# Softmax sums and softmax product earlier in the odd steps of a local transformer's hand-written order

## The chip, the cores and the metric

The kernel runs on one core of a Trainium2 chip. The metric is device time in microseconds of one execution. The core has five instruction queues that run beside each other and meet only at semaphores: TensorE (PE in the rows; its weight loads are PEld), VectorE (DVE), ScalarE (ACT), GpSimd (POOL) and SyncE (SP), which here only starts DMAs.

## The reference, cut to what matters

Eight blocks in a row update an activation x of 4 sequences x 512 tokens x 128 channels. The change touches the sixth, a local transformer of six layers, which takes most of the time:

```
for i in range(DEPTH):                                  # 6 layers
    x = attn_layer(shift_tokens(x), Wqkv[i], ...) + x
    x = ffn_layer(shift_tokens(x), ln_g[i], ...) + x

# attn_layer: 16 heads of 64; windows of 32 queries that see 64 keys
q, k = l2norm(q) * q_scale, l2norm(k) * k_scale
q = q * cos * scale + rotate_half(q) * sin * scale       # and k likewise with 1 / scale
sim = einsum('bhwie,bhwje->bhwij', bq, bk2) * 8          # masked
attn = softmax(sim, -1)
out = einsum('bhwij,bhwje->bhwie', attn, bv2)

# ffn_layer
xn = (x - mean) / sqrt(var + 1e-5) * g + b
a, gate = split(xn @ W1 + b1)
return a * gelu(gate) @ W2 + b2
```

## The kernel before

The class `LocalTransformer` (some 1,600 us of the profiled execution) writes the order of every queue out by hand. Work is cut into 12 half-layers `hl` (a layer for two of the four sequences). A half-layer has 4 units `u` of 128 tokens of both sequences, and a unit has two steps `g`, one for two of its four windows each; so a half-layer has 8 steps `w = g % 8`, and there are 96 steps. Odd steps (`half == 1`, w = 1, 3, 5, 7) are the ones that the change touches.

Each step is a software pipeline. In step g the queues do the scores and the softmax of step g, the rotary projection ("rotate", four pieces of 512 columns: two for the queries, two for the keys) for step g + 3, the scaling to unit length ("unit") and the transposes ("by feature") for step g + 2, and what follows the softmax of step g - 1 (turning the probabilities, weighing the values). A half-layer's feed-forward part runs "beside" the attention of the next half-layer: the tables `BESIDE_DVE`, `BESIDE_PE` and so on say in which step and slot. On VectorE, step w = 1 has the layer norm's statistics (`v_stats`, slot 0) and its rows (`v_norm`, slot 1); w = 3 and w = 5 have the gated hidden layer (`v_gate`, slot 0) of one sequence each; w = 7 has nothing. Half-layer 0 has none of it, since nothing precedes it.

The names and lines that the steps of the prediction touch, by engine:

- VectorE. `v_scores`: maxima (L2518) and their subtraction (L2523). `v_rotate`: two products (L2463 and L2468; L2468 raises `rotated_half`) and, behind the second and the fourth piece, sums of squares (L2475, `square_sums`). `v_unit`: the queries' scaling (L2508, `q_unit`). `v_normalise`: it waits for the exponentials (`exped`), sums them (L2532) and inverts the sums (L2535, `inverses`). `v_stats` (L2558, L2561), `v_norm` (L2579, `mlp_rows`), `v_gate` (L2592).
- GpSimd. `p_rotate` adds the two products (L2937); `p_unit` scales the keys (L2944); `p_soft` waits for `inverses` and multiplies the exponentials by them (L2950, `soft`).
- ScalarE. Squares of the rotation's pieces (L2749; the third waits for the `square_sums` of the first two), the exponentials (L2796), copies of the values (L2759) and of the transposes (L2770), the token shift (L2820), a first guess of the layer norm's root (L2789), the turned layer-norm rows (L2829).
- TensorE. Rotate (L2168), values (L2177), by feature (L2189), scores (L2205, L2212), turning the probabilities (L2227, it waits for `soft`), weighing (L2250), the shift (L2285, L2286), turning the layer-norm rows (L2295, it waits for four of the eight `mlp_rows` at a time), up (L2316) and down (L2330).

PSUM has 8 banks and every TensorE piece has a fixed one; TensorE waits until the last reader of that bank has finished. Where the prediction speaks of a bank: `TURN_P, WEIGH, PROJECT, TURN_X, SHIFT, TURN = (6, 4), (4, 6), 6, (1, 5), 7, (1, 4)`, `FEATURE, VALUES = (7, 3, 1, 0), (3, 1, 6, 6)`, and `UP = (7, 3, 5, 5, 7, 4)`.

TensorE's order in step w = 1, past the weighing: values 1, rotate 2, by feature 0, values 2, by feature 1, rotate 3, turn 0 (L2295), values 3, turn 1 (L2295), by feature 2 and 3, and then, as the first of step w = 2, the turning of the probabilities (L2227). The wait in question on VectorE is

```
def v_normalise(self, e, g):
    ...
    e.wait_ge(*s.at("exped", g + 1))
```

Of the kernel before, what the change touches and what calls it, by code (L numbers as in the profile page):

```python
# [290 lines left out]
def after(e, ends):  # L291
    for sem, value in ends:
        e.wait_ge(sem, value)


class Prologue:
# [52 lines left out]
    def gpsimd(self, e):  # L349
        K = self.K  # L350
        e.memset(K.onesf, 1.0).then_inc(K.s["first_cleared"], 1)
        e.memset(K.xT[:, :, 0:32], 0.0).then_inc(K.s["first_cleared"], 1)
        e.memset(K.xT[:, :, 32 + S:34 + S], 0.0).then_inc(K.s["first_cleared"], 1)
        e.memset(K.zeros, 0.0).then_inc(K.s["first_cleared"], 1)
        for i, guard in enumerate((-1e-24, 64.0 / 9 * 1e-24, 64.0 / 9 * 1e-5)):
            e.memset(K.guards[:, i:i + 1], guard).then_inc(K.s["first_cleared"], 1)

    def vector(self, e):
        K = self.K
        e.memset(K.ones3, 1.0).then_inc(K.s["ones"], 1)  # L360
        e.wait_ge(K.s["tau"], 16)
        e.tensor_scalar(K.tauB, K.tauB, SCALE8, None, ALU.mult).then_inc(K.s["tau_scaled"], 1)
# [1559 lines left out]
class LocalTransformer:  # L1922
# [414 lines left out]
    def vector(self, e):  # L2337
        K, s = self.K, self.s
        after(e, self.before)
        for _ in self.x_centre_steps(e, 1):  # L2340
            pass
        self.extra = iter(())
        self.mlp_root = self.unit_root = 0
        for i in range(4):
            self.v_rotate(e, 0, i)
        for r in range(2):
            self.v_rotate(e, r + 1, 0)
            self.v_unit(e, r)
            for i in range(1, 4):
                self.v_rotate(e, r + 1, i)  # L2350
        for g in range(self.NG + 1):
            u, half = divmod(g, 2)
            hl, w = divmod(g, 8)
            this, last, turned, placed = g < self.NG, g >= 1, g + 3 < self.NG, g + 2 < self.NG
            if half == 0:
                if this:
                    self.v_beside(e, hl, w, 0)
                if last:
                    self.v_turned_p(e, g - 1)
                if this:  # L2360
                    self.v_scores(e, g, 0)
                    self.v_scores(e, g, 1)
                if turned:
                    self.v_rotate(e, g + 3, 0)
                if placed:
                    self.v_unit(e, g + 2)
                if turned:
                    self.v_rotate(e, g + 3, 1)
                if this:
                    self.v_normalise(e, g)  # L2370
                if turned:
                    self.v_rotate(e, g + 3, 2)
                if last:
                    self.v_project(e, u - 1)
                if turned:
                    self.v_rotate(e, g + 3, 3)
            else:
                if this:
                    self.v_scores(e, g, 0)
                if last:  # L2380
                    self.v_turned_p(e, g - 1)
                if this:
                    self.v_scores(e, g, 1)
                if turned:
                    self.v_rotate(e, g + 3, 0)
                if placed:
                    self.v_unit(e, g + 2)
                if this:
                    self.v_beside(e, hl, w, 0)
                if turned:  # L2390
                    self.v_rotate(e, g + 3, 1)
                if this:
                    self.v_beside(e, hl, w, 1)
                    self.v_normalise(e, g)
                if turned:
                    self.v_rotate(e, g + 3, 2)
                if this:
                    self.v_beside(e, hl, w, 2)
                if turned:
                    self.v_rotate(e, g + 3, 3)  # L2400
        f = self.NF - 1
        self.v_stats(e, f)
        self.v_norm(e, f)
        self.next.v_start(e)
        self.next.v_prepare(e, 0, s.at("kept_added", 1), s.at("mlp_turned", 2 * self.NF))
        self.next.fill(99)
        self.v_gate(e, f, 0)
        self.next.v_spread(e)
        self.v_gate(e, f, 1)
        e.wait_ge(*s.at("kept_added", 2))  # L2410
        for bb in range(2):
            self.v_down(e, f, bb)
# [432 lines left out]
    def gpsimd(self, e):  # L2845
        K, s = self.K, self.s
        e.wait_ge(*self.window.s.at("gate", 2))
        e.memset(K.xT[:, 0:2, 32:33], 0.0).then_inc(s("cleared"), 1)
        after(e, self.before)
        self.p_tables(e, 0)  # L2850
        e.memset(K.xT[:, 2:4, 32:33], 0.0).then_inc(s("cleared"), 1)
        e.memset(self.VS, 0.0).then_inc(s("cleared"), 1)
        for hidden in self.hT:
            e.memset(hidden[:, 2, :], 1.0).then_inc(s("cleared"), 1)
        for i in range(4):
            self.p_rotate(e, 0, i)
        for r in range(2):
            self.p_rotate(e, r + 1, 0)
            self.p_unit(e, r)
            for i in range(1, 4):  # L2860
                self.p_rotate(e, r + 1, i)
        self.p_pad(e, 0)
        for g in range(self.NG + 1):
            u, half = divmod(g, 2)
            hl, w = divmod(g, 8)
            this, turned, placed = g < self.NG, g + 3 < self.NG, g + 2 < self.NG
            if half == 0:
                if turned:
                    self.p_rotate(e, g + 3, 0)
                if placed:  # L2870
                    self.p_unit(e, g + 2)
                if turned:
                    self.p_rotate(e, g + 3, 1)
                if this:
                    self.p_soft(e, g)
                if turned:
                    self.p_rotate(e, g + 3, 2)
                if this:
                    self.p_beside(e, hl, w, 0)
                if turned:  # L2880
                    self.p_rotate(e, g + 3, 3)
                if this:
                    self.p_beside(e, hl, w, 1)
            else:
                if turned:
                    self.p_rotate(e, g + 3, 0)
                if placed:
                    self.p_unit(e, g + 2)
                if turned:
                    self.p_rotate(e, g + 3, 1)  # L2890
                if this:
                    self.p_soft(e, g)
                if turned:
                    self.p_rotate(e, g + 3, 2)
                    self.p_rotate(e, g + 3, 3)
                if placed:
                    self.p_pad(e, u + 1)
        self.p_rows(e, 0)
        self.p_kept(e, self.NF - 1)
        e.wait_ge(*s.at("shift_mm", self.NF))  # L2900
        e.wait_ge(*s.at("mlp_kept", self.NF))
        self.p_rows(e, 1)
        e.wait_ge(*s.at("projected", self.NU))
        self.next.p_start(e)
# [307 lines left out]
```

## Time and profile before

| | |
|---|---|
| three runs | 2454.34, 2461.9, 2462.45 us; median 2461.9 us |
| profiled execution, first to last instruction | 2453.9 us |
| lowest of the runs less that span | 0.4 us |
| mean granted TensorE clock of that execution | 0.960 of full speed |
| busy share of that span | PE 92%, PEld 63%, DVE 76%, ACT 53%, POOL 47% |

The profile gives the span of one execution, and no other time of it; what lies around the span is small, since the lowest run is only 0.4 us longer. A busy share is an average over eight different blocks, so the prediction reads the local transformer by its steps. In the rows, a time in square brackets is how long the engine stood idle before that instruction, and behind the arrow stands what ended the idle time. Times are us from the start of the span: a row of the timeline has the start, the duration, the engine, the line, the operation and how many were merged. A row of the windows has a stretch, its length, the busy us and in brackets the instructions of PE, PEld, DVE, ACT and POOL, the granted TensorE clock as a share of full speed, the DMA share and GB/s.

### The profile page before, as it was taken

The numbers are of one execution on the slowest core, as the hardware profiler recorded it, in microseconds if no ns is written. First come the engines' busy times: TensorE is split into PE (matmuls) and PEld (weight loads), VectorE is DVE, ScalarE is ACT, GpSimd is POOL, SyncE is SP. The second block draws the span as 40 slices with busy tenths as digits, with TensorE's granted clock in tenths as the row PEclk, the third lists the DMA queues.
The fourth block names the chain that finished last, engine by engine and source line by source line (L and its number), as shares of the span: only waits on it lengthen the run. The fifth ranks groups of instructions, "written<-read, shape, count | busy, mean of one in ns | idle before, by whom it ended". The sixth has DMA issues, their size and how long they took to land.

```text
span 2453.9 us, 83619 instructions
## 1 busy us (share of the span) xinstructions
PE 2258.2 (92%) x36334; PEld 1535.8 (63%) x36430; DVE 1855.3 (76%) x4185; ACT 1294.0 (53%) x2400; POOL 1156.2 (47%) x856
## 2 busy tenths in 40 slices
PE   8999897878999999999999999999999999879985
PEld 4568553445666666766766666767667676645564
DVE  6732577779988889798988888897989888546612
ACT  3523253355666656666566666566665665325331
POOL 1036300046666556665656656665656655300064
PEclk8989898999999999999999999999999999879898
DMA  9012100010101211021111111121111110220012
GB/s 300 31 29 41 56 2 1 1 31 20 46 24 37 68 45 33 20 68 37 41 37 31 57 45 33 37 68 28 33 37 33 36 42 20 53 88 2 20 37 77
DMA packets 63736, 106.92 MB, mean 44 GB/s; under 512 B 11700, under 2 KB 48831, under 8 KB 56844
## 3 DMA queue, kind: packets, MB, share of 16 engines
q1 hardware_dynamic: 57626, 93.00, 13.4%
q0 software_dynamic: 4736, 8.29, 1.6%
q8 instruction: 288, 4.72, 0.8%
q14 instruction: 76, 0.62, 0.1%
q10 hardware_dynamic: 1010, 0.29, 0.1%
HBM read 42.55 MB, written 13.24 MB: 23 GB/s over the span
## 4 chain that ended last, share of the span: by engine, by line
PE 63%; DVE 12%; POOL 11%; issue 9%; ACT 3%; DMA 1%; POOLq 0%; SPq 0%; ACTq 0%; DVEq 0%
PE ps L2168 10%; PE ps L2271 6%; PE ps L2250 5%; POOL mem L2937 5%; PE ps L2212 4%; PE ps L2189 4%; PE ps L2177 4%; PE ps L2227 3%; POOL mem L2950 3%; PE ps L2330 3%; PE ps L2316 3%; PE ps L2307 2%; PE ps L1181 2%; PE ps L1662 2%; POOL mem L2944 2%
## 5 line engine op out<-in xcount | busy, mean ns | idle before, releaser
L2937 POOL TENSOR_TENSOR mem<-mem 128x512 f32<-128x512 f32 x384 | 571.6, 1496 | 547.9 <-DVE mem L2468 544.6
L2168 PE MATMUL ps<-mem 128*128 128x512 f32 x768 | 379.8, 606 | 9.5 <-DVE mem L2468 4.2
L2770 ACT ACTIVATE mem<-ps 128x512 f32<-128x512 f32 x384 | 221.4, 604 | 156.4 <-PE ps L2189 155.9
L2749 ACT ACTIVATE mem<-ps 128x512 f32<-128x512 f32 x384 | 220.7, 597 | 142.7 <-PE ps L2168 112.1
L2463 DVE TENSOR_TENSOR mem<-ps,mem 128x512 f32<-128x512 f32 x384 | 258.3, 673 | 12.7 <-ACT mem L2749 12.7
L2468 DVE TENSOR_TENSOR mem<-ps,mem 128x512 f32<-128x512 f32 x384 | 260.7, 679 | 0.0
L2189 PEld LDWEIGHTS ps<-mem 128*128 128x128 f32 x1536 | 182.4, 141 | 115.2 <-issue 95.2
L2250 PEld LDWEIGHTS ps<-mem 64*64 64x64 f32 x12288 | 192.8, 136 | 80.3 <-issue 78.4
L2475 DVE TENSOR_REDUCE mem<-mem 128x16 f32<-128x1024 f32 x192 | 231.7, 1207 | 0.0
L2950 POOL TENSOR_TENSOR mem<-mem 128x1024 f32<-128x1024 f32 x96 | 182.5, 1902 | 98.1 <-DVE mem L2535 98.1
L2189 PE MATMUL ps<-mem 128*128 128x128 f32 x1536 | 211.0, 273 | 5.9 <-DVE mem L2508 3.1
L2250 PE MATMUL ps<-mem 64*64 64x32 f32 x12288 | 204.7, 221 | 10.2 <-issue 7.6
L2518 DVE TENSOR_REDUCE mem<-ps 128x8 f32<-128x512 f32 x192 | 131.4, 685 | 101.4 <-PE ps L2212 101.4
L2177 PE MATMUL ps<-mem 128*128 128x512 f32 x384 | 202.2, 608 | 2.7 <-DVE mem L2523 1.0
L2168 PEld LDWEIGHTS ps<-mem 128*128 128x128 f32 x768 | 130.6, 190 | 114.9 <-issue 90.3
L2944 POOL TENSOR_TENSOR mem<-mem 128x1024 f32<-128x1024 f32 x96 | 182.3, 1899 | 11.5 <-DVE mem L2508 11.5
L2271 PE MATMUL ps<-mem 128*128 128x128 f32 x1536 | 184.6, 279 | 2.5 <-ACT mem L2812 2.5
L2271 PEld LDWEIGHTS ps<-mem 128*128 128x128 f32 x1536 | 181.2, 196 | 8.4 <-issue 5.7
L2212 PEld LDWEIGHTS ps<-mem 64*32 64x32 f32 x12288 | 128.0, 105 | 47.6 <-issue 47.6
L840 ACT ACTIVATE mem<-ps,mem 77x512 f32<-77x512 f32 x192 | 116.5, 679 | 70.4 <-PE ps L584 70.4
L1226 POOL DMA_INDIRECT mem<-x,mem x74 | 74.5, 1007 | 163.0 <-DVE mem L1075 141.1
L2212 PE MATMUL ps<-mem 64*32 64x64 f32 x12288 | 144.7, 226 | 5.6 <-issue 5.6
(307 smaller groups left out, 4135.1 us busy)
## 6 DMA issues: line engine op xcount, KB each, us to landing
mem<-mem SPq DMA_DIRECT2D x48, 768.0 KB, 5.8
mem<-in_Wqkv SPq DMA_DIRECT2D x6, 1536.0 KB, 6.6
mem<-mem SPq DMA_DIRECT2D x36, 256.0 KB, 3.5
y<-mem SPq DMA_DIRECT2D x8, 512.0 KB, 6.0
mem<-in_W12T SPq DMA_DIRECT2D x8, 512.0 KB, 7.7
mem<-y SPq DMA_DIRECT2D x16, 256.0 KB, 4.8
mem<-in_L3W SPq DMA_DIRECT2D x16, 256.0 KB, 5.6
mem<-in_L2Wo SPq DMA_DIRECT2D x6, 512.0 KB, 6.9
```

What stands on the lines that cost most here:

```text
L2168: e.matmul(self.K.ps[:, o, :], self.columns(u, bb), self.K.l2[l % 2]["Wqkv"][:, 512 * i:512 * i + 512], start=True, stop=True, skip_group_ ...
L2177: e.matmul(self.K.ps[:, k, :], self.columns(u, bb), self.K.l2[l % 2]["Wqkv"][:, 2048 + 512 * j:2560 + 512 * j], start=True, stop=True, ski ...
L2189: last = e.transpose(ps[:, o, 128 * c:128 * c + 128], self.T1[r % 2][k][:, h:h + 128], self.K.ident)
L2212: last = e.matmul(ps[row:row + 32, banks[odd], at:at + 64], self.qT[ur][64 * hp:64 * hp + 64, bb, c, 32 * wn:32 * wn + 32], self.kT[ur][64 ...
L2250: last = e.matmul(ps[64 * hp:64 * hp + 64, banks[wi], at:at + 32], src[keys, bb, 128 * c + 64 * hp:128 * c + 64 * hp + 64], self.PT[keys, ...
L2271: last = e.matmul(ps[:, k, 128 * bb:128 * bb + 128], self.oT[:, c, bb, :], self.K.l2[l % 2]["Wo"][:, c, :], start=c == 0, stop=c == 7, ski ...
L2463: e.tensor_tensor(h3(t1)[:, hh], src, bc(self.CT[:, t4, k, :], 1, 8), ALU.mult)
L2468: e.tensor_tensor(view(self.T2[:, 512 * j:512 * j + 512], "p (h a c) -> p h a c", h=8, a=2), swapped, bc(view(self.SN[:, t4, k, :], "p (a ...
L2475: e.tensor_reduce(self.ss[bb][:, H * k:H * k + H], h3(self.SQ), AX.X, ALU.add).then_inc(s("square_sums"), 1)
L2937: e.tensor_tensor(t1[:, cols], t1[:, cols], self.T2[:, cols], ALU.add).then_inc(s("rotated"), 1)
L2944: e.tensor_tensor(h3(self.T1[z][1]), h3(self.T1[z][1]), bc(self.sr[z][:, H:2 * H], 2, 64), ALU.mult).then_inc(s("k_unit"), 1)
L2950: e.tensor_tensor(p, p, bc(self.sms[g % 2], 2, 64), ALU.mult).then_inc(self.s("soft"), 1)
```

## The change

In the odd steps, VectorE takes `v_normalise` directly behind `v_unit`, ahead of what runs beside in slot 0, of rotate 1, and of what runs beside in slot 1. GpSimd takes `p_soft` ahead of the second piece of the rotation. No instruction is added or removed, and the even steps stay as they were.

```
@@ vector, odd steps @@
                 if placed:
                     self.v_unit(e, g + 2)
                 if this:
+                    self.v_normalise(e, g)
                     self.v_beside(e, hl, w, 0)
                 if turned:
                     self.v_rotate(e, g + 3, 1)
                 if this:
                     self.v_beside(e, hl, w, 1)
-                    self.v_normalise(e, g)
                 if turned:
                     self.v_rotate(e, g + 3, 2)
@@ gpsimd, odd steps @@
                 if placed:
                     self.p_unit(e, g + 2)
+                if this:
+                    self.p_soft(e, g)
                 if turned:
                     self.p_rotate(e, g + 3, 1)
-                if this:
-                    self.p_soft(e, g)
-                if turned:
                     self.p_rotate(e, g + 3, 2)
                     self.p_rotate(e, g + 3, 3)
```

VectorE's queue in step w = 1 of a half-layer with a feed-forward part beside it, from the queries' scaling (L2508) on, before (L2483 to L2492 refine the layer norm's root):

```order
L2508 TENSOR_TENSOR mem<-mem 128x1024
L2558 BN_STATS mem<-mem 128x6 x8
L2561 BN_AGGR mem<-mem 128x2 x8
L2463 TENSOR_TENSOR mem<-ps,mem 128x512
L2483 SCALAR_TENSOR_TENSOR mem<-mem 128x8
L2468 TENSOR_TENSOR mem<-ps,mem 128x512
L2486 SCALAR_TENSOR_TENSOR mem<-mem 128x8
L2475 TENSOR_REDUCE mem<-mem 128x16
L2489 SCALAR_TENSOR_TENSOR mem<-mem 128x8
L2492 SCALAR_TENSOR_TENSOR mem<-mem 128x8
L2579 TENSOR_SCALAR mem<-mem 128x128 x8
L2532 TENSOR_REDUCE mem<-mem 128x16
```

The same stretch of VectorE's queue with the change:

```order
L2508 TENSOR_TENSOR mem<-mem 128x1024
L2532 TENSOR_REDUCE mem<-mem 128x16
L2535 RECIPROCAL mem<-mem 128x16
L2558 BN_STATS mem<-mem 128x6 x8
L2561 BN_AGGR mem<-mem 128x2 x8
L2463 TENSOR_TENSOR mem<-ps,mem 128x512
L2483 SCALAR_TENSOR_TENSOR mem<-mem 128x8
L2468 TENSOR_TENSOR mem<-ps,mem 128x512
L2486 SCALAR_TENSOR_TENSOR mem<-mem 128x8
L2475 TENSOR_REDUCE mem<-mem 128x16
L2489 SCALAR_TENSOR_TENSOR mem<-mem 128x8
L2492 SCALAR_TENSOR_TENSOR mem<-mem 128x8
```

The sums and their inversion (L2532, L2535) now stand ahead of the statistics (L2558), so everything down to the layer-norm rows (L2579) waits behind them, and behind the exponentials for which they wait.

GpSimd's queue from the first piece of the rotation of an odd step to that step's last instruction (a copy of keys, L2960), before:

```order
L2937 TENSOR_TENSOR mem<-mem 128x512
L2944 TENSOR_TENSOR mem<-mem 128x1024
L2937 TENSOR_TENSOR mem<-mem 128x512
L2950 TENSOR_TENSOR mem<-mem 128x1024
L2937 TENSOR_TENSOR mem<-mem 128x512 x2
L2960 COPY mem<-mem 128x16x32
```

The same step with the change, where every line number of `p_rotate`, `p_unit`, `p_soft` and `p_pad` is lower by one:

```order
L2936 TENSOR_TENSOR mem<-mem 128x512
L2943 TENSOR_TENSOR mem<-mem 128x1024
L2949 TENSOR_TENSOR mem<-mem 128x1024
L2936 TENSOR_TENSOR mem<-mem 128x512 x3
L2959 COPY mem<-mem 128x16x32
```

The softmax product (L2950, now L2949) moved ahead of the rotation's second piece, directly behind the keys' scaling.

## Rows read from the trace of the kernel before

**Rows 1.** The page, part 4: the chain that ended last, by engine.

```profile
PE 63%; DVE 12%; POOL 11%; issue 9%; ACT 3%; DMA 1%; POOLq 0%; SPq 0%; ACTq 0%; DVEq 0%
```

**Rows 2.** Windows: one half-layer.

```profile
1355.00:1490.00 135.00, 130.38 (x2577) 91.89 (x2573) 117.05 (x217) 83.69 (x155) 79.90 (x54) 1.00 0.17 48
```

**Rows 3.** Waits: engine, line waited for: us in total, times, longest us.

```profile
PE ps L2227 <- POOL mem L2950: 27.6, 25, 1.8
PE ps L2295 <- DVE mem L2579: 18.5, 12, 5.5
```

**Rows 4.** Timeline of TensorE, w = 1 of half-layers 6 and 11.

```profile
1368.00 0.66 PE L2295 MATMUL ps<-mem 128*128 128x128 f32 x4 [0.97 <-DVE mem L2579]
1372.42 1.09 PE L2227 MATMUL ps<-mem 128*128 128x128 f32 x8 [1.59 <-POOL mem L2950]
...
2045.27 1.09 PE L2227 MATMUL ps<-mem 128*128 128x128 f32 x8 [1.59 <-POOL mem L2950]
```

**Rows 5.** Timeline of VectorE, w = 1 of half-layer 6.

```profile
1360.37 1.21 DVE L2508 TENSOR_TENSOR mem<-mem 128x1024 f32<-128x1024 f32 x1
1361.50 1.64 DVE L2558 BATCH_NORM_STATS2 mem<-mem 128x6 f32<-128x128 f32 x8
...
1366.83 2.14 DVE L2579 TENSOR_SCALAR mem<-mem 128x128 f32<-128x128 f32 x8
1368.88 1.21 DVE L2532 TENSOR_REDUCE mem<-mem 128x16 f32<-128x1024 f32 x1
...
1370.30 0.63 DVE L2463 TENSOR_TENSOR mem<-ps,mem 128x512 f32<-128x512 f32 x1
```

**Rows 6.** Timeline of ScalarE, w = 1 of half-layer 6.

```profile
1360.42 0.60 ACT L2820 ACTIVATE mem<-ps 128x512 f32<-128x512 f32 x1 [2.69 <-PE ps L2286]
...
1361.87 1.07 ACT L2796 ACTIVATE mem<-mem 128x1024 f32<-128x1024 f32 x1
...
1370.92 0.77 ACT L2829 ACTIVATE mem<-ps,mem 128x512 f32<-128x512 f32 x1
```

**Rows 7.** Windows: a stretch right behind an idle TensorE; columns as in rows 2.

```profile
531.97:535.38 3.41, 3.04 (x8) 1.91 (x9) 2.69 (x5) 2.08 (x5) 2.20 (x3) 0.50 0.00 0
...
2108.93:2112.34 3.41, 3.41 (x5) 1.21 (x4) 0.75 (x1) 0.71 (x2) 0.00 (x0) 0.50 0.02 5
```

**Rows 8.** Timeline of TensorE: idle stretches, and one operation at either clock.

```profile
518.73 2.23 PE L2168 MATMUL ps<-mem 128*128 128x512 f32 x4 [2.16 <-DVE mem L2468]
...
530.50 1.09 PE L2189 MATMUL ps<-mem 128*128 128x128 f32 x8 [2.63 <-DVE mem L2508]
...
1299.67 1.02 PE L2177 MATMUL ps<-mem 128*128 128x512 f32 x2
...
2109.79 1.91 PE L2177 MATMUL ps<-mem 128*128 128x512 f32 x2
```

**Rows 9.** Timelines of four engines, w = 7 of half-layer 4.

```profile
1196.03 1.06 ACT L2796 ACTIVATE mem<-mem 128x1024 f32<-128x1024 f32 x1
1196.43 1.22 DVE L2508 TENSOR_TENSOR mem<-mem 128x1024 f32<-128x1024 f32 x1
1198.74 1.90 POOL L2944 TENSOR_TENSOR mem<-mem 128x1024 f32<-128x1024 f32 x1
1198.77 1.21 DVE L2475 TENSOR_REDUCE mem<-mem 128x16 f32<-128x1024 f32 x1
1200.84 1.25 ACT L2749 ACTIVATE mem<-ps 128x512 f32<-128x512 f32 x2
1202.46 0.61 ACT L2759 ACTIVATE mem<-ps 128x512 f32<-128x512 f32 x1
1203.79 1.09 PE L2227 MATMUL ps<-mem 128*128 128x128 f32 x8 [0.60 <-POOL mem L2950]
```

**Rows 10.** Timelines of VectorE and TensorE, w = 5 of half-layer 5.

```profile
1299.49 1.41 DVE L2592 SCALAR_TENSOR_TENSOR mem<-ps,mem 128x512 f32<-128x512 f32 x2
1302.24 0.60 PE L2189 MATMUL ps<-mem 128*128 128x128 f32 x4
```

More of the change, by code:

```diff
@@ L2388, in vector @@
                 if this:
+                    self.v_normalise(e, g)
                     self.v_beside(e, hl, w, 0)
@@ L2393, in vector @@
                     self.v_beside(e, hl, w, 1)
-                    self.v_normalise(e, g)
                 if turned:
@@ L2888, in gpsimd @@
                     self.p_unit(e, g + 2)
-                if turned:
-                    self.p_rotate(e, g + 3, 1)
                 if this:
@@ L2893, in gpsimd @@
                 if turned:
+                    self.p_rotate(e, g + 3, 1)
                     self.p_rotate(e, g + 3, 2)
```

## The prediction

> **What bounds the kernel now.** The chain that ended last comes first: 63% of the span lies on TensorE, 12% on VectorE and 11% on GpSimd [rows 1]. Then one half-layer of the local transformer alone: TensorE is busy 130.38 of 135.00 us at full clock (1.00), VectorE 117.05, GpSimd 79.90 [rows 2]. So in this block TensorE sets the pace, and an earlier result of another engine is worth only the TensorE idle time that it removes. The waits give that idle time: 27.6 us in 25 waits before the turning of the probabilities (L2227) on the softmax product of GpSimd, and 18.5 us in 12 waits before the turning of the layer-norm rows (L2295) on VectorE [rows 3]. The change aims at the first of the two, and the second is what it can lengthen. The 25 waits fall in odd steps only: 11 of 1.6 us in w = 1, from half-layer 1 to half-layer 11 [rows 4], 0.60 us as in w = 7 [rows 9] in 13 plain steps (w = 7, and w = 1, 3, 5 of half-layer 0, which has nothing beside it), and the longest, 1.8 us, in the last step, which has nothing left to be moved. In w = 3 and w = 5 there is none.
>
> **Step w = 1, with the layer norm beside it (11 times).** Before, the queries' scaling ends at 1360.37 + 1.21 = 1361.58 and the statistics start with it, at 1361.50 [rows 5]. The exponentials run only from 1361.87 to 1362.94, since ScalarE has the token shift ahead of them and waited 2.69 us for that [rows 6]. The old place of the sums, at 1368.88, never met this. The new place does: the sums cannot start before about 1363.00 (end of the exponentials, with an estimated 0.06 for the semaphore). From the start of the sums to the next instruction behind the inversion it is 1370.30 - 1368.88 = 1.42 us [rows 5], so the statistics start at 1364.42, and are 2.92 us late: 1.50 of waiting and 1.42 of work that stood behind them before. Queued behind the wait on VectorE are the statistics, the root, rotate 1 and the layer-norm rows (L2579), each of which follows from the one before, so the rows are 2.92 us late too. ScalarE, which guesses the root between them, is held for the same time in its own queue. TensorE waits for those rows: L2295 goes from 1368.00 to 1370.92, and its idle time there from 0.97 to 3.89 us [rows 4]. What is won: GpSimd has the softmax product done well before, so the 1.59 us at L2227 go. TensorE's balance is 2.92 - 1.59 = 1.33 us lost. There is one thing more: the second half of L2227 writes bank 4, whose reader is ScalarE's copy of the second turned block (L2829). It ended at 1371.69 [rows 6] and would end at 1374.61, when TensorE, 1.33 us late, would like to be in that bank at about 1374.3 (the middle of the 1.09 us from 1372.42, plus 1.33). That is 0 to 0.45 us more, depending on how fast TensorE gets there. I take 1.5 us a step: 11 x 1.5 = 16.5 us.
>
> **TensorE's clock.** 3.89 us is a longer idle stretch than TensorE has anywhere else in this block's steady part. After 2.16 us idle at 518.73 the clock stayed; after 2.63 us idle ahead of L2189 at 530.50 it stood at 0.50, that is 1.2 instead of 2.4 GHz, for 3.41 us, and likewise at 2108.93 [rows 7, 8]. The idle times of 0.97 and 1.59 us in w = 1 left it at 1.00 [rows 2, 4]. A pair of L2177 takes 1.91 us at the low level against 1.02 [rows 8]. A low stretch of 3.41 us on a busy TensorE does half its work, so it costs 1.7 us. Bounds: nothing, if the clock stays, and 3.4 us for two such stretches. 3.89 is nearer to the 2.63 that was enough, and above it, so I take one fall in each step: 11 x 1.7 = 18.7 us.
>
> The Trainium skill, "TensorE: Matmul & The Clock Gate", section "HAM oscillation — how this bites in real kernels", tells of a loop whose waits between bursts of matmuls return the clock to its low level in every round, so that each burst starts slow; that is the sum above. [...]
>
> **Plain odd steps (14).** Here the exponentials end at 1197.09, before the scaling's 1197.65 [rows 9], so the sums wait for nothing, and GpSimd can do the softmax product directly behind the keys' scaling, from 1200.64 instead of about 1201.85. That would remove the 0.60 us. But rotate 1 and its sums of squares (L2475) stand 1.42 us later, so they end at 1201.40 instead of 1199.98; ScalarE's third square, which waits for them, starts at about 1201.45 instead of 1200.84 [rows 9]; and its queue behind it, with the copy of the last values (L2759) which frees bank 6 for L2227, moves from an end of 1203.07 to about 1203.5. So L2227 can start at about 1203.57 instead of 1203.79: 0.22 us won in 13 of them (in one the wait is nothing as it is), -2.9 us. Bounds: nothing, and all 0.6, 8.2 us.
>
> **Steps w = 3 and w = 5 (22).** The sums come ahead of the gated hidden layer, and the exponentials are there. In w = 5 the gates start at 1300.91 instead of 1299.49, so the second ends at 1302.32 (1.41 us for two) [rows 10]. It is the reader of bank 7, which "by feature 0" (L2189) wants at 1302.24 [rows 10]: with a semaphore and a weight load it starts about 0.2 to 0.25 us late. In w = 3 the reader of bank 7 is the first gate and is in time. TensorE has no other idle time there to win. I take 11 x 0.23 = +2.5 us; bounds 0 and 3.
>
> **Sum.** 16.5 + 18.7 - 2.9 + 2.5 = 34.8 us. On the profiled execution's span that is 2453.9 + 35 = 2489 us. The median of the runs is 8 us above that execution; on the median it is 2461.9 + 35 = 2497 us, which I forecast.
>
> **The rivals.**
> - The waits are as above but the clock stays up, or falls rarely. [...] Against: rows 7 and 8. The 18.7 us go: about 2478 us, from 2468 (with all 8.2 us of the plain steps and nothing of banks 4 and 7) to 2484.
> - Faster. The idle time at L2227 that the change can reach goes, 27.6 - 1.8 = 25.8 us, and none comes at L2295: 2436 us. It turns on how late the layer-norm rows are in w = 1. Late by 1.59 us, a step is even; I read 2.92. If the exponentials were ready when the scaling ends, the rows would be 1.42 us late and the idle time 2.4 us, under the stretch that brought the clock down, so 11 x 0.17 us and 2.9 to 8.2 us of the plain steps are won, 2452 to 2457 us; the whole 2436 needs rows that are late for nobody. What could shorten the wait is a TensorE that comes into w = 1 earlier against VectorE, and the plain steps give it some 0.2 us of the 1.5.
> - No change. The lost time is absorbed, because something later in the round waits for neither engine. Against: VectorE itself waits for TensorE's scores in nearly every step, since it has 18 us less work in a half-layer [rows 2]. About 2462 us, from 2456 to 2468.
>
> **How the numbers follow.** The forecast has a chance of 0.60, and its own range is 2478 to 2512 us (per step 1.33 to 1.8 without the clock, a fall in most or in all steps at 0.9 to 2.3 us). The clock that stays has 0.18, no change or a little won 0.14, clearly faster 0.08. To hold the time 8 times in 10 the range takes the first two and a little of the third: 2466 to 2512 us. A difference of under 0.5% (12 us) is about what cannot be told from no change here. Slower by more than that: 0.60 and most of the second rival, 0.73; within: 0.19; faster: 0.08.
>
> **What would show it.** In w = 1: VectorE idle about 1.4 us before L2532, released by the exponentials (L2796); the idle time before L2295 at 3.9 us, and none, or a few tenths, before L2227; the granted clock at 0.50 for a few us behind it, 11 times. In w = 7: L2227 with a few tenths of idle time left, no longer put down to GpSimd but to the copies of ScalarE. In w = 5: a short idle time before the first L2189. The half-layer grows from 135 us to about 138. The prediction is wrong if L2532 starts in w = 1 with no wait, if the idle time before L2295 stays under 2 us, or if the clock holds at 1.00 from half-layer 1 on.

## The result, and the profile after

The changed kernel takes 2486.82 us (median of 4 runs, 2480.3 to 2496.24) against 2462.18 us before (4 runs, 2454.34 to 2469.53). The ratio on record is 1.0123 with a 95% interval of 1.0098 to 1.0149, so the change costs 24 to 37 us. (The quotient of the two medians is 1.0100; here and below the ratio on record is used, with its interval.) The profiled execution has a span of 2486.8 us, 32.9 more than before. A second measurement (below, `after_again`) gave 1.0135 (1.0104 to 1.0165).

The page, part 4, of the kernel after (the chain that ended last, by engine) answers to [rows 1]:

```profile
PE 67%; DVE 18%; issue 6%; ACT 5%; POOL 1%; DMA 1%; SPq 0%; POOLq 0%; ACTq 0%; DVEq 0%
```

GpSimd has left the chain (11% to 1%), as was meant, and VectorE has come into it (12% to 18%). The waits of TensorE and VectorE in the kernel after (total, times, longest) say where, and answer to [rows 3]:

```profile
PE ps L2295 <- DVE mem L2579: 47.2, 12, 5.5
PE ps L2227 <- ACT mem L2759: 6.6, 14, 0.8
PE ps L2227 <- ACT mem L2829: 3.4, 7, 0.5
...
DVE mem L2532 <- ACT mem L2796: 18.7, 13, 2.9
```

The 27.6 us before the turning of the probabilities (L2227) on GpSimd's product are gone. The wait for the layer-norm rows (L2295) grew from 18.5 to 47.2 us; without the one of 5.5 us at the end of the block, which was there before too, that is 1.18 to 3.79 us in each of 11 steps. VectorE has a new wait: the softmax sums (L2532) on the exponentials (L2796), in the 11 steps and in two places where it waited before too. The timelines of VectorE, GpSimd, ScalarE and TensorE in w = 1 of half-layer 4, kernel after, answer to [rows 4 to 6]:

```profile
1101.48 1.21 DVE L2508 TENSOR_TENSOR mem<-mem 128x1024 f32<-128x1024 f32 x1
1103.97 1.22 DVE L2532 TENSOR_REDUCE mem<-mem 128x16 f32<-128x1024 f32 x1 [1.28 <-ACT mem L2796]
...
1105.39 1.58 DVE L2558 BATCH_NORM_STATS2 mem<-mem 128x6 f32<-128x128 f32 x8
...
1110.50 2.14 DVE L2579 TENSOR_SCALAR mem<-mem 128x128 f32<-128x128 f32 x8
...
1105.65 1.90 POOL L2949 TENSOR_TENSOR mem<-mem 128x1024 f32<-128x1024 f32 x1
...
1101.42 0.60 ACT L2820 ACTIVATE mem<-ps 128x512 f32<-128x512 f32 x1 [2.68 <-PE ps L2286]
...
1102.87 1.07 ACT L2796 ACTIVATE mem<-mem 128x1024 f32<-128x1024 f32 x1
...
1111.67 1.11 PE L2295 MATMUL ps<-mem 128*128 128x128 f32 x4 [3.84 <-DVE mem L2579]
1112.58 1.91 PE L2177 MATMUL ps<-mem 128*128 128x512 f32 x2
```

Read it from the top: the scaling ends at 1102.69, the sums start at 1103.97 when the exponentials are done, the statistics start at 1105.39 instead of with the end of the scaling, and 5.1 us later come the layer-norm rows, for which TensorE has been idle 3.84 us. GpSimd's product is done at 1107.55, over eight microseconds before L2227 wants it. And the pair of L2177 behind the idle stretch takes 1.91 us, not 1.02. Windows of the kernel after, 3.4 us from L2295 on, in four of the eleven steps (columns as in [rows 2]):

```profile
1111.67:1115.07 3.40, 3.40 (x12) 2.26 (x13) 3.40 (x9) 1.42 (x3) 1.15 (x1) 0.56 0.00 0
1249.26:1252.66 3.40, 3.40 (x10) 2.26 (x11) 3.40 (x9) 1.41 (x3) 1.15 (x1) 0.50 0.00 0
1389.40:1392.80 3.40, 3.26 (x22) 2.49 (x22) 3.40 (x9) 2.44 (x5) 1.16 (x1) 1.00 0.02 5
...
1662.77:1666.17 3.40, 3.26 (x22) 2.50 (x22) 3.40 (x9) 2.44 (x5) 1.15 (x1) 1.00 0.00 0
```

The granted clock stands between 0.50 and 0.69 in nine of the eleven (1.2 GHz for most of the stretch), and at 1.00 in the two of half-layers 6 and 8. In the profiled executions of `after_again` and `e2_only_w1` (below), which have the same order in these steps, it fell in ten and in all eleven. What a step w = 1 costs is seen from its scores mask (L2205) to that of the next step. TensorE, kernel before, half-layers 4 and 6:

```profile
1084.28 0.38 PE L2205 MATMUL ps<-mem 128*128 128x512 bf16 x1
1104.53 0.38 PE L2205 MATMUL ps<-mem 128*128 128x512 bf16 x1
...
1353.33 0.38 PE L2205 MATMUL ps<-mem 128*128 128x512 bf16 x1
1373.56 0.38 PE L2205 MATMUL ps<-mem 128*128 128x512 bf16 x1
```

and the same four of the kernel after:

```profile
1094.42 0.38 PE L2205 MATMUL ps<-mem 128*128 128x512 bf16 x1
1117.58 0.38 PE L2205 MATMUL ps<-mem 128*128 128x512 bf16 x1
...
1371.93 0.38 PE L2205 MATMUL ps<-mem 128*128 128x512 bf16 x1
1393.86 0.38 PE L2205 MATMUL ps<-mem 128*128 128x512 bf16 x1
```

In half-layer 4 the step goes from 20.25 to 23.16 us, 2.91 more; in half-layer 6, where the clock stayed up, from 20.23 to 21.93, 1.70 more. Read in the same way in all eleven half-layers, the step took 20.1 to 20.3 us before, 20.21 on average. After, it takes 21.93 and 21.71 us in half-layers 6 and 8, at full clock, and 22.7 to 23.9 us, 23.41 on average, in the nine others. So one fall of the clock costs 1.6 us on average, between 0.9 and 2.0; the step is 2.91 us longer on average, 32 us in all eleven.

The other odd steps, kernel after: TensorE at the end of w = 7 of half-layer 4, and at "by feature 0" in w = 5 of the same half-layer:

```profile
1216.88 1.06 PE L2227 MATMUL ps<-mem 128*128 128x128 f32 x8 [0.46 <-ACT mem L2759]
...
1179.85 1.02 PE L2168 MATMUL ps<-mem 128*128 128x512 f32 x2
1180.88 0.63 PE L2189 MATMUL ps<-mem 128*128 128x128 f32 x4
```

and the last two in the kernel before:

```profile
1166.80 1.02 PE L2168 MATMUL ps<-mem 128*128 128x512 f32 x2
1167.66 0.60 PE L2189 MATMUL ps<-mem 128*128 128x128 f32 x4
```

The wait at L2227 in w = 7 went from 0.60 [rows 9] to 0.46 us and now ends with ScalarE's copy of the values; L2189 in w = 5 starts 1.03 instead of 0.86 us behind the rotation, 0.17 us late. From mask to mask (median of half-layers 1 to 10), w = 7 goes from 15.39 to 15.21 us and w = 5 from 19.49 to 19.70; w = 3 stays at 18.96.

### The profile page after: what moved, and what is told of

Its sections match the earlier page's. It is cut to its first block, busy times and chain, and to the rows that moved or that the text cites. A ratio compares the mean times of both kernels' runs of the same rounds, so it can differ in the third digit from the quotient of the medians.

```text
span 2486.8 us, 83619 instructions
## 1 busy us (share of the span) xinstructions
PE 2272.5 (91%) x36334; PEld 1542.9 (62%) x36430; DVE 1855.9 (75%) x4185; ACT 1293.1 (52%) x2400; POOL 1155.1 (46%) x856
## 4 chain that ended last, share of the span: by engine, by line
PE 67%; DVE 18%; issue 6%; ACT 5%; POOL 1%; DMA 1%; SPq 0%; POOLq 0%; ACTq 0%; DVEq 0%
PE ps L2168 11%; PE ps L2271 7%; PE ps L2250 6%; PE ps L2189 4%; PE ps L2212 4%; PE ps L2177 4%; PE ps L2227 3%; PE ps L2330 3%; DVE mem L2475 2%; PE ps L2316 2%; PE ps L2307 2%; PE ps L1181 2%; DVE mem L2468 2%; PE ps L580 2%; PE ps L1662 2%
## 5 line engine op out<-in xcount | busy, mean ns | idle before, releaser
L2168 PE MATMUL ps<-mem 128*128 128x512 f32 x768 | 380.7, 608 | 9.2 <-DVE mem L2468 4.2
L2189 PEld LDWEIGHTS ps<-mem 128*128 128x128 f32 x1536 | 184.8, 143 | 114.9 <-issue 96.4
L2189 PE MATMUL ps<-mem 128*128 128x128 f32 x1536 | 214.4, 276 | 4.5 <-POOL mem L2943 2.8
L2177 PE MATMUL ps<-mem 128*128 128x512 f32 x384 | 207.6, 623 | 3.3 <-ACT mem L2770 1.4
L2949 POOL TENSOR_TENSOR mem<-mem 128x1024 f32<-128x1024 f32 x96 | 182.4, 1900 | 22.5 <-DVE mem L2535 22.5
```

Of the source, the lines that this page charges most:

```text
L2168: e.matmul(self.K.ps[:, o, :], self.columns(u, bb), self.K.l2[l % 2]["Wqkv"][:, 512 * i:512 * i + 512], start=True, stop=True, skip_group_ ...
L2177: e.matmul(self.K.ps[:, k, :], self.columns(u, bb), self.K.l2[l % 2]["Wqkv"][:, 2048 + 512 * j:2560 + 512 * j], start=True, stop=True, ski ...
L2189: last = e.transpose(ps[:, o, 128 * c:128 * c + 128], self.T1[r % 2][k][:, h:h + 128], self.K.ident)
```

## The experiments

The theory: the loss is made in the 11 steps w = 1, where the softmax sums wait on VectorE for exponentials that are not ready, with the layer norm queued behind them, and where the clock then falls. The rivals: the loss is spread over all odd steps (1); GpSimd's half makes it (2); the clock costs nothing (3); not the wait, the sums' own time is enough (4); further rivals are named where they come up. All ratios are to the kernel before, run beside it, with 95% intervals.

**All odd steps but w = 1** (`e1_all_but_w1`): both halves of the change depend on

```
early = w != 1 or hl == 0
```

> The change in all odd steps but the 11 steps w = 1 that have the layer norm beside them, which keep the order of before. Theory (the loss is made in w = 1 by the sums' wait for the exponentials): 0 to 5 us below the kernel before, about 2460 us; no new low-clock stretches inside the local transformer; L2295 idle again about 1 us each. Rival 1 (the loss is spread over the odd steps: later gates, later rotate 1): still 15 to 25 us slower than before, about 2480. Rival 2 (GpSimd's softmax product ahead of rotate 1 makes the loss): also about 2480.

Measured: 1.0008 (0.9991 to 1.0024). L2295 waits 18.7 us in all, as before. The other 37 odd steps cost and bring nothing that can be told; rivals 1 and 2 fall for them.

**Only w = 1** (`e2_only_w1`):

```
early = w == 1 and hl >= 1
```

> The change only in the 11 steps w = 1 with the layer norm beside them, all other odd steps as before. Theory: the whole loss, 25 to 35 us over the kernel before, about 2490 us, with L2295 idle 3.8 us each. Rival 1 (spread over the odd steps): 5 to 10 us over before, about 2470.

Measured: 1.0145 (1.0120 to 1.0171), the whole loss of the change; L2295 waits 47.5 us. With the run before, the loss lies in these 11 steps and nowhere else.

**VectorE's half alone** (`e3_vector_alone`), GpSimd's queue as before.

> VectorE's half of the change alone, GpSimd in the order of before. Theory: the same as with the whole change within 4 us, about 2487 us, since the softmax product in w = 1 is then done by about 2.5 us later, at the end of rotate 1 and still ahead of L2227. Rival 2 (GpSimd's half makes the loss): near the kernel before, about 2463 us.

Measured: 1.0228 (1.0208 to 1.0249). The expectation missed: without GpSimd's half, VectorE's half costs nearly twice as much. The timelines of VectorE and GpSimd in w = 1 of half-layer 4 show why (L2953 is here the softmax product, L2940 the rotation's sum):

```profile
1118.75 1.21 DVE L2475 TENSOR_REDUCE mem<-mem 128x16 f32<-128x1024 f32 x1
1119.88 0.25 DVE L2489 SCALAR_TENSOR_TENSOR mem<-mem 128x8 f32<-128x8 f32 x1
1120.16 1.82 DVE L2492 SCALAR_TENSOR_TENSOR mem<-mem 128x8 f32<-128x8 f32 x1
1122.02 2.14 DVE L2579 TENSOR_SCALAR mem<-mem 128x128 f32<-128x128 f32 x8
...
1118.84 1.26 POOL L2940 TENSOR_TENSOR mem<-mem 128x512 f32<-128x512 f32 x1 [3.29 <-DVE mem L2468]
1120.06 1.90 POOL L2953 TENSOR_TENSOR mem<-mem 128x1024 f32<-128x1024 f32 x1
```

The last step of the layer norm's root (L2492) works on 8 numbers a partition and takes 0.17 us in the kernel after; here it takes 1.82 us, and ends at 1121.98, just behind GpSimd's product, which began 0.1 us before it and ended at 1121.96. The rows are late by 1.65 us more, L2295 waits 65.2 us instead of 47.2. The Trainium skill, "SBUF — State Buffer", section "SBUF: two separate sides", states a pair of ports that a GpSimd instruction which reads SBUF and a VectorE instruction with two inputs in SBUF take in turn, each for its whole duration, and L2492 is of that kind. This run agrees with it (1.82 us, to the product's end), and `e7_soft_later` tests it.

**The change with TensorE kept warm** (`e4_kept_warm`), in the turning of the first block of layer-norm rows:

```
if bb == 0 and f < self.NF - 1:
    after(e, self.freed[k])
    self.K.keep_warm(e, 12, k)
e.wait_ge(*s.at("mlp_rows", 8 * f + 4 * bb + 4))
```

> The whole change, and in w = 1 twelve matmuls of ones into the bank of the first turned block, written over at once, fill TensorE's new idle time ahead of L2295 (about 2.7 of 3.8 us). Theory with the clock's share: the low stretches behind w = 1 go, and with them 15 to 20 us: about 2470 us, 8 to 14 us over before. Rival 3 (the low clock costs nothing, since TensorE waits anyway behind it): as with the change alone, 2485 us or, if the matmuls come in the way, more.

Measured: 1.0063 (1.0041 to 1.0085), against 1.0123 of the change and 1.0145 of `e2_only_w1`, which was run beside it. The same stretch of TensorE's timeline, w = 1 of half-layer 4 (L282 are the added matmuls, L2298 is the former L2295), and a window over half-layers 1 to 11:

```profile
1105.79 1.02 PE L2168 MATMUL ps<-mem 128*128 128x512 f32 x2
1108.10 2.76 PE L282 MATMUL ps<-mem 128*128 128x512 bf16 x12 [1.29 <-ACT mem L2762]
1110.70 0.63 PE L2298 MATMUL ps<-mem 128*128 128x128 f32 x4
1111.17 1.02 PE L2177 MATMUL ps<-mem 128*128 128x512 f32 x2
...
690.00:2110.00 1420.00, 1383.52 (x26812) 960.76 (x26812) 1215.27 (x2253) 870.90 (x1612) 844.06 (x580) 1.00 0.15 39
```

The layer-norm rows come no sooner (L2298 starts 3.89 us behind the end of the rotation, at 1106.81), but the clock stays at 1.00 and L2177 takes 1.02 us. So 0.6%, about 15 us, of the change's 1.2% are the clock's, and rival 3 falls. The masks say the same: the step w = 1 takes 21.72 us on average of the eleven (21.65 to 21.84) instead of 23.12, which is 1.40 us a step or 15 us.

**GpSimd's half alone** (`e5_gpsimd_alone`), VectorE's queue as before.

> GpSimd's half of the change alone: the softmax product ahead of rotate 1 in the odd steps, VectorE in the order of before. Theory (the loss is made on VectorE in w = 1): none of it, L2295 idle about 1 us as before; rotate 1 reaches GpSimd later, so that VectorE's second product of rotate 3 waits about 1 us for it in some steps, which TensorE need not see: 2460 to 2475 us. Rival 2 (GpSimd's half makes the loss): about 2487 us.

Measured: 1.0076 (1.0055 to 1.0096), 2480.32 us, above the expected 2475. L2295 waits 20.1 us in all, 1.6 more than before, so hardly any of it is made there. The waits of VectorE and its timeline in w = 1 of half-layer 4 (L2472 is the second product of rotate 3, L2940 GpSimd's sum of rotate 1):

```profile
DVE mem L2472 <- POOL mem L2940: 54.0, 46, 1.5
...
1113.49 0.69 DVE L2472 TENSOR_TENSOR mem<-ps,mem 128x512 f32<-128x512 f32 x1 [1.50 <-POOL mem L2940]
```

The product needs VectorE's late sums, rotate 1 stands behind the product, and VectorE may not overwrite rotate 1's operand until GpSimd has read it: 1.2 us lost in nearly every odd step. TensorE feels a part of it: by the masks the steps w = 0, 1, 2 and 5 are 0.2 to 0.5 us longer than before, and only w = 7 is shorter (15.03 instead of 15.39 us). In the kernel after, VectorE has no wait for GpSimd at this place, since VectorE's half makes the sums early. So each half alone is slower than the kernel before, VectorE's by more than the whole change and GpSimd's by less, and each has a loss that the other half removes: rival 2 has a cause of its own, but it is not what the change lost.

**Exponentials first** (`e6_exp_first`): the change, and on ScalarE in the 11 steps

```
first = w == 1 and hl >= 1
if first:
    self.a_exp(e, g)
if this:
    self.a_beside(e, hl, w, 0)      # the token shift
```

> The whole change, and in the 11 steps w = 1 ScalarE takes the exponentials ahead of the token shift, so that they are done when the queries' scaling ends. Theory: VectorE's wait of 1.3 us ahead of L2532 in w = 1 goes; the statistics start 1.4 us late instead of 2.9; the softmax product now runs beside the root's first step (L2483), which then waits for GpSimd's port as L2492 did when VectorE's half ran alone, some 0.5 us; L2295 idle 2.4 to 3 us instead of 3.8, the clock falls in fewer steps: 2463 to 2478 us. Rival 4 (the wait is not what costs; the 1.4 us of sums ahead of the statistics are enough): as with the change alone, 2483 to 2490 us.

Measured: 1.0085 (1.0051 to 1.0119), 2486.83 us (the quotient of the medians is 1.0107), outside the expected time and inside that of rival 4. On VectorE the steps went as expected; VectorE and GpSimd (L2952 is the product), w = 1 of half-layer 4:

```profile
1106.35 1.21 DVE L2532 TENSOR_REDUCE mem<-mem 128x16 f32<-128x1024 f32 x1
...
1107.76 1.58 DVE L2558 BATCH_NORM_STATS2 mem<-mem 128x6 f32<-128x128 f32 x8
...
1110.49 0.82 DVE L2483 SCALAR_TENSOR_TENSOR mem<-mem 128x8 f32<-128x8 f32 x1
...
1109.38 1.90 POOL L2952 TENSOR_TENSOR mem<-mem 128x1024 f32<-128x1024 f32 x1
...
PE ps L2295 <- DVE mem L2579: 38.3, 12, 5.5
```

The sums start with the end of the scaling, with no wait; the root's first step (L2483) stretches from 0.17 to 0.82 us and ends just behind GpSimd's product, the same contention as above; L2295 waits (38.3 - 5.5) / 11 = 2.98 us a step instead of 3.79. But 2.98 us idle brought the clock down in nine of eleven steps, as 3.79 had, where fewer were expected, so only the 0.8 us a step could be won, and the interval overlaps that of the change. By its time alone this run does not refute rival 4; `e9_exp_first_warm` does more.

**VectorE's half, product one piece later** (`e7_soft_later`), in GpSimd's queue of the 11 steps:

```
self.p_rotate(e, g + 3, 1)
self.p_rotate(e, g + 3, 2)
self.p_soft(e, g)
```

> VectorE's half alone, and in the 11 steps w = 1 GpSimd's softmax product one piece later, behind rotate 2. Theory (in VectorE's half alone the product held the port that the last step of the layer norm's root needs): L2492 back from 1.8 to 0.2 us, L2295 idle 3.8 instead of 5.3 us, and in its place TensorE waits 1 to 2 us for the product at L2227. Rival 5 (the root's step is late for another reason, a semaphore of rotate 1): L2492 stays at 1.8 us.

Measured: 1.0190 (1.0156 to 1.0224). VectorE, w = 1 of half-layer 4:

```profile
1112.13 0.17 DVE L2492 SCALAR_TENSOR_TENSOR mem<-mem 128x8 f32<-128x8 f32 x1
1112.33 2.15 DVE L2579 TENSOR_SCALAR mem<-mem 128x128 f32<-128x128 f32 x8
```

With the product moved away, L2492 is back at 0.17 us and L2295's wait at 47.5 us: the stretched root step was the product's doing, and rival 5 falls. The ratio's interval overlaps that of `e3_vector_alone`, since L2227 now waits for the product, up to 2.6 us.

**Layer norm first** (`e8_norm_first`): an attempt at a better order. From the kernel before, the sums of squares of rotate 1 go behind `v_norm` and `v_normalise` in the 11 steps, and ScalarE's squares of rotate 2 and 3 to the end of its step.

> From the kernel before: plain steps as in the change; in the 11 steps w = 1 the sums of squares of rotate 1 (L2475) behind the layer-norm rows and the softmax sums, GpSimd's softmax product ahead of rotate 1, and ScalarE's squares of rotate 2 and 3 at the end of its step. Theory: in w = 1 TensorE waits for the layer-norm rows at L2295 and for the product at L2227 because VectorE has no idle time there, so what neither of them needs is put behind both: L2295 idle 0 to 0.2 us instead of 1.1, L2227 1.0 to 1.5 us, about 1 us won a step, and 4 us in the plain steps: 2446 to 2456 us. Rival 6: VectorE, later at the end of the step, makes TensorE wait in w = 2 for the turned probabilities, and nothing is won: 2458 to 2466 us.

Measured: 1.0040 (1.0023 to 1.0057), 2470.06 us, above both expected times. TensorE and VectorE, w = 1 to w = 2 of half-layer 4 (L2968 is GpSimd's product, L2469 and L2474 are VectorE's two products of a rotation, L2764 is ScalarE's square):

```profile
1105.64 1.09 PE L2227 MATMUL ps<-mem 128*128 128x128 f32 x8 [1.59 <-POOL mem L2968]
1107.34 0.39 PE L2205 MATMUL ps<-mem 128*128 128x512 bf16 x1 [0.60 <-DVE mem L2474]
...
1106.00 0.69 DVE L2469 TENSOR_TENSOR mem<-ps,mem 128x512 f32<-128x512 f32 x1 [1.31 <-ACT mem L2764]
```

L2295 waits 0.1 us a step, as expected, but L2227 still 1.59, and the scores mask (L2205) waits for VectorE's rotate 2, whose bank it needs. VectorE was idle for 1.31 us ahead of that rotate 2, in each of the 11 steps, until ScalarE's squares came, which this run had put at the end of ScalarE's step: what is put off in w = 1 is wanted in w = 2. From mask to mask w = 1 is 0.5 us shorter than before (19.72), and w = 2 0.7 us longer (median 17.12 instead of 16.45). Rival 6 holds in its outcome, at another place than it named; the order without ScalarE's move was not run.

**The change again, and exponentials first with TensorE kept warm** (`after_again`, `e9_exp_first_warm`), side by side; the second joins the edits of `e6_exp_first` and `e4_kept_warm`, with nine matmuls.

> The whole change once more, to stand beside the next kernel on the same chip: 1.010 to 1.015 times the kernel before by every theory.

> The whole change, the exponentials ahead of the token shift in the 11 steps w = 1, and nine matmuls of ones ahead of L2295, which keep TensorE's clock up. Theory: with the clock's fall out of the way (it alone was 0.6% of the 1.2%), what the sums' wait for the exponentials costs is seen by itself: about 0.9 us a step, 10 us less than with the matmuls alone, so 1.000 to 1.004 times the kernel before. Rival 4 (the wait does not cost, the sums' own 1.4 us do): 1.005 to 1.008, as with the matmuls alone.

Measured: 1.0135 (1.0104 to 1.0165) and 1.0039 (1.0017 to 1.0061). With both the wait and the clock's fall taken away, 0.96 of the 1.35% that the change costs is gone. Between the matmuls alone (1.0063) and these the difference is 0.24%, 6 us where 10 were expected, and the intervals overlap: the times alone do not tell the theory from rival 4. The traces do. The masks of w = 1 and w = 2 in half-layer 4, with the matmuls alone and with the exponentials first too:

```profile
1093.19 0.60 PE L2205 MATMUL ps<-mem 128*128 128x512 bf16 x2
1114.92 0.60 PE L2205 MATMUL ps<-mem 128*128 128x512 bf16 x2
...
1092.16 0.38 PE L2205 MATMUL ps<-mem 128*128 128x512 bf16 x1
1113.10 0.38 PE L2205 MATMUL ps<-mem 128*128 128x512 bf16 x1
```

That is 21.73 and 20.94 us, both at full clock; over the eleven half-layers it is 21.65 to 21.84 and 20.82 to 21.04 us, 0.79 us apart on average. So the wait costs TensorE 0.79 us a step, 9 us in all, even though the root's first step now meets GpSimd's product. The steps that kept the full clock without added matmuls agree: 20.83 and 20.95 us in `e6_exp_first`, 21.71 and 21.93 with the change. Rival 4 is right about the rest: without the wait and at full clock the step is still 0.72 us longer than the 20.21 of before. The rows come 1.84 us late there (1.41 from the sums, 0.43 from the root), of which L2227 gives back 1.59 and spends 0.48 on bank 4. Of the change's 2.91 us a step, 1.40 are thus the clock's, 0.79 the wait's and 0.72 the sums'.

## Why the prediction was right

The forecast was 34.8 us and a ratio of 1.014; measured were 30 us (24 to 37) and 33 us in the second measurement. By its steps:

- **The wait for the exponentials** was read as 1.50 us, from the old start of the statistics at 1361.50 to 1363.00, which is 1.42 us from the scaling's end; from there it is 1.34 us on average of the 11 steps (1.28 us idle in the row above). Right; `e1_all_but_w1` and `e2_only_w1` place the whole loss in these steps, and `e9_exp_first_warm` beside `e4_kept_warm` shows what the wait costs in them.
- **L2295's idle time** was to be 3.89 us and is 3.79. The statistics start 2.77 us behind the scaling's end, 2.85 us later than before, where 2.92 was taken, and the way from them to the rows takes 5.11 instead of 5.33 us, in part because the root's first step no longer meets GpSimd's key scaling (0.17 us instead of 0.18 to 0.32).
- **L2227's 1.59 us** went, and the second half waits 0.48 us for bank 4 (L2829) in 7 of 11 steps, the 0 to 0.45 us that were allowed for. TensorE's loss without the clock is 1.51 us a step by `e4_kept_warm` (21.72 against 20.21), where 1.5 was taken.
- **The clock** fell in nine of eleven steps, not in all; a fall cost 1.6 us on average, where 1.7 was taken. That is 14 us by this count and 15 us by `e4_kept_warm`, where 18.7 had been taken. This is the term that was too large, and how many steps it strikes differs from execution to execution (nine, ten, eleven). The length of the idle stretch, by which it was argued, is a weak sign. The prediction put the fall at 2108.93 beside the one after 2.63 us, but the longest idle stretch just ahead of it is the one below, of 1.78 us ("issue": it waited for nothing that the profile shows), shorter than the 2.16 us at 518.73 that left the clock up:

```profile
2108.16 0.32 PE L2250 MATMUL ps<-mem 64*64 64x32 f32 x7 [1.78 <-issue]
```

- **The plain steps** win 0.14 us of waiting (0.60 to 0.46), where 0.22 was taken; the copy of the last values, which frees bank 6, holds TensorE as worked out. **w = 5** loses 0.17 us, where 0.23 was taken. By the masks it is 0.18 won and 0.21 lost. Together they cannot be told from nothing, as `e1_all_but_w1` shows (1.0008).
- **The half-layer** was to grow from 135 to about 138 us. From L2295 of half-layer 1 to that of half-layer 11, ten half-layers, it is 1377.1 instead of 1347.1 us: 137.7 instead of 134.7 each. (The upper end of the forecast's own range adds up to 2510 us by the prices given, not 2512; nothing hangs on it.)

One of its rivals was priced wrongly. With exponentials that are ready when the scaling ends, it expected 2452 to 2457 us, faster than before; `e6_exp_first` made them ready and was slower (1.0085). It had taken 2.4 us idle to be too short to lower the clock, and it had the rows 1.42 us late, without the 0.64 us by which the root's first step meets GpSimd's product.

What the prediction also did not see is why GpSimd's half belongs to VectorE's: it priced the product's new place by its start alone. Left in its old place it would have met the layer norm's root and cost another 1.65 us a step (`e3_vector_alone`), and without VectorE's half it holds up rotate 1 (`e5_gpsimd_alone`).

The clock at 0.50 behind L2295 in nine of eleven steps, and its cost by `e4_kept_warm`, are what the prediction had compared with a loop of the Trainium skill ("TensorE: Matmul & The Clock Gate", section "HAM oscillation — how this bites in real kernels"), in which each round starts at the low clock behind its wait; the trace agrees in these nine.

## What to carry to other kernels

A result that is taken earlier in an in-order queue is only early if its inputs are: compare the time at which the new place is reached with the end of the producer in each kind of step, not in the mean, and then price everything that is queued behind the new wait. An engine that sets the pace may pay for an idle stretch twice, once in waiting and once at a lower clock behind it: here a step lost 1.5 us in waiting and 1.4 us more by the clock. What moves ahead costs its own time too, even where it waits for nothing (0.7 us a step here). Where two engines share operands or ports, a move on one of them is tried with its partner's move and without: each half of this change had a loss that the other half removed.

## What was not expected of the hardware

- A VectorE instruction on 8 numbers a partition took 1.82 us instead of 0.17, and another 0.82, while a GpSimd product of two SBUF operands ran beside it; each ended within 0.1 us of the product's end. Moving the product brought it back to 0.17.
- Idle stretches of the same length do not always lower the clock: of eleven of 3.5 to 3.9 us, nine were followed by the low level and two, of 3.6 us among them, were not; of eleven of 2.5 to 3.1 us in `e6_exp_first`, nine were. In the kernel before, the clock fell behind a stretch of 1.78 us and stayed up behind one of 2.16 us.
- A stretch of 3.8 us filled for 2.7 us with matmuls whose results are thrown away was followed by the full clock in all eleven steps of `e4_kept_warm`.
